# Weighing a head group's samples on GpSimd without the wait for VectorE's one-hot

### Which function is being tuned?

```python
K = einsum('bmd,ed->bme', k, Wk) + bk          # B = 4 batches, M = 154, D = 128
V = einsum('bmd,ed->bme', v, Wv) + bv
off = ...                                      # H = 16 heads, NK = 5 points each, Q = 512
loc_x = mod(ref + off + loc, sign_lens)
x0 = floor(ix); dx = ix - x0; i0 = x0; i1 = i0 + 1
sk = 0.5 * (w0 * gather(Kh, i0) + w1 * gather(Kh, i1))      # w0 = 1 - dx, w1 = dx
sv = 0.5 * (w0 * gather(Vh, i0) + w1 * gather(Vh, i1))
attn = softmax(einsum('bhqd,bhqkd->bhqk', Qh / sqrt(HD), sk))
ctx = einsum('bhqk,bhqkd->bhqd', attn, sv)
x = x + ctx @ Wo.T + bo
# then: top-4 of 32 experts, a dense attention, top-2 of 8 experts
```

### What does the change do?

The weighing of a head group's samples no longer waits for the one-hot that VectorE makes in the same step. It still waits for the weights and for the samples, which are all that it reads. Nothing else changes.

```diff
-            def weigh_values(q, half, g):
+            def weigh_values(q, half):
                 pool.wait_ge(s["coef_ready"], q + 1)
                 pool.wait_ge(s["vv_used"], NK * (q + 1))
-                pool.wait_ge(s["oh_main"], min(g + OH_LEAD + 1, ALL_STEPS))
                 mine = slice(half * QT * GH // 2, (half + 1) * QT * GH // 2)
                 w = coef[:, q % 2, mine].rearrange("p q k s -> p q (k s)").unsqueeze(2).to_broadcast([P, QT * GH // 2, HD, NK * 2])
                 v = vv[:, q % 3, mine].rearrange("p q c k s -> p q c (k s)")
                 pool.tensor_tensor(v, v, w, ALU.mult).then_inc(s["vw_ready"], 1)
...
                 if k == 3 and 1 <= q <= B * NG:
-                    weigh_values(q - 1, 0, g)
+                    weigh_values(q - 1, 0)
                 if k == 4 and 1 <= q <= B * NG:
-                    weigh_values(q - 1, 1, g)
+                    weigh_values(q - 1, 1)
```

### What does the profiler show before the change?

How to read it: one execution, slowest core, us unless ns; L and a number is a source line. 1 busy time by engine, 2 the same in 40 slices (tenths; PEclk the granted TensorE clock), 3 DMA queues, 4 the chain that set the end, 5 groups by cost and what they waited for, 6 DMA issues and landing times.

```text
span 931.4 us, 13749 instructions
## 1 busy us (share of the span) xinstructions
PE 628.5 (67%) x3899; PEld 394.3 (42%) x3927; DVE 598.3 (64%) x1499; ACT 418.9 (45%) x906; POOL 423.6 (45%) x441
## 2 busy tenths in 40 slices
PE   4588888788782736999347276778752214999991
PEld 2243343344341415989123133434321113887880
DVE  2777898888986893787246248877546675343343
ACT  2386978769891323555212144444321011443442
POOL 3317544678686882000568843553200003556541
PEclk9998998989996567999667589998755556999996
DMA  5697986557750133554261110000030000111115
GB/s 158 216 312 236 335 275 209 196 195 230 256 201 14 60 105 96 160 143 132 60 226 29 30 34 7 12 1 11 1 113 0 1 0 20 41 37 44 41 35 144
DMA packets 82753, 102.83 MB, mean 110 GB/s; under 512 B 11317, under 2 KB 66169, under 8 KB 82298
## 3 DMA queue, kind: packets, MB, share of 16 engines
q1 hardware_dynamic: 58618, 80.04, 26.3%
q0 software_dynamic: 6592, 13.51, 4.8%
q10 hardware_dynamic: 17472, 8.39, 3.1%
HBM read 82.25 MB, written 19.66 MB: 109 GB/s over the span
## 4 chain that ended last, share of the span: by engine, by line
PE 37%; DVE 27%; ACT 10%; POOL 9%; issue 8%; DMA 4%; another core or an unknown queue 2%; SPq 1%; ACTq 0%; DVEq 0%; POOLq 0%
POOL xs L612 5%; PE PS L2009 4%; DVE nmx L1340 3%; PE PS L1987 3%; PE PS L1992 3%; PE PS L1918 2%; DVE oh L1200 2%; PE PS L2000 2%; ACT oh L811 2%; PE PS L1890 2%; PE PS L1724 2%; PE PS L1892 2%; PE PS L1817 2%; POOL yb L651 2%
## 5 line engine op out<-in xcount | busy, mean ns | idle before, releaser
L651 POOL DMA_INDIRECT yb<-ys,yrow x64 | 61.6, 962 | 115.5 <-DMA ys<-y 93.4
L612 POOL DMA_INDIRECT xs<-xn,row x64 | 80.8, 1263 | 18.6 <-issue 13.6
L717 POOL DMA_INDIRECT xg<-xrows,tok x39 | 37.5, 961 | 108.8 <-DVE tok L1549 97.3
L1200 DVE TENSOR_SCALAR oh<-oh,pcol 128x2048 bf16<-128x2048 bf16 x80 | 70.2, 878 | 14.1 <-DMA oh<-index 12.6
L1719 PE MATMUL PS<-oh,T 128*128 128x512 bf16 x212 | 63.9, 406 | 18.3 <-ACT oh L812 15.1
L1724 PE MATMUL PS<-oh,T 128*32 128x512 bf16 x960 | 71.9, 408 | 0.5 <-issue 0.4
L1340 DVE TENSOR_REDUCE nmx<-PS 128x4 f32<-128x616 f32 x64 | 48.7, 793 | 30.0 <-remote 14.5
L811 ACT ACTIVATE oh<-oh,pcol 128x512 bf16<-128x512 bf16 x80 | 57.8, 722 | 15.1 <-DMA oh<-index 15.1
L607 POOL TENSOR_TENSOR vv<-vv,coef 128x640 f32<-128x640 f32 x32 | 47.6, 1490 | 25.1 <-DVE oh L1200 24.4
L812 ACT ACTIVATE oh<-oh,pcol 128x512 bf16<-128x512 bf16 x80 | 57.8, 722 | 2.6
L722 POOL DMA_INDIRECT zrows<-yo,dst x39 | 38.6, 989 | 44.2 <-DVE yo L1572 39.4
(11 more groups left out here) (370 smaller groups left out, 1758.9 us busy)
## 6 DMA issues: line engine op xcount, KB each, us to landing
oh<-index SPq DMA_DIRECT2D x80, 512.0 KB
oh<-index SPq DMA_DIRECT2D x80, 128.0 KB
x<-xs SPq DMA_DIRECT2D x96, 64.0 KB, 1.9
ys<-y ACTq DMA_DIRECT2D x48, 128.0 KB, 2.2
w0r<-in_w SPq DMA_DIRECT2D x8, 384.0 KB, 5.5
xs<-nil SPq DMA_DIRECT2D x8, 256.0 KB
wg1r<-in_wg SPq DMA_DIRECT2D x1, 2048.0 KB
wu1r<-in_wu SPq DMA_DIRECT2D x1, 2048.0 KB
```

What stands on the lines that cost most here:

```text
L612: pool.indirect_dma_start(xs[:], bass.IndirectOffsetOnAxis(ap=row0[:, QT * b + t, k:k + 1], axis=0), xn1[:, b % 2, t, :], None).then_inc(s ...
L651: pool.indirect_dma_start(yb[:, b % 2, t, k, :], None, ys[:], bass.IndirectOffsetOnAxis(ap=yrow0[:, QT * b + t, k:k + 1], axis=0))\
L1200: dve.tensor_scalar(main, main, pcol[:, 0:1], None, ALU.is_equal).then_inc(s["oh_main"], 1)
```

### How fast was the old version?

| what | us |
| --- | --- |
| median of 3 runs | 924.6 (923.34 to 936.1) |
| the profiled execution | 933.25, span 931.4 |
| busy: PE, VectorE, ScalarE, GpSimd | 628.5, 598.3, 418.9, 423.6 |
| VectorE busy in 60:120, 120:180, 180:240, 240:300 | 48.78, 52.80, 53.20, 48.04 |
| GpSimd busy in the same stretches | 32.53, 29.61, 44.06, 45.75 |
| granted clock in the same stretches | 0.94, 0.91, 0.91, 0.87 |
| one-hot of VectorE (L1200), 80 times: shortest, median, longest | 0.660, 0.753, 2.248 |

### Did it help?

Slower: a run takes 1.3% more time than it did.

The kernel became slower. Over 41 runs of each the medians are 939.05 us after and 928.59 us before; the ratio is 1.0128, with a 95% interval of 1.0105 to 1.0152, so the change costs 11.9 us, between 9.7 and 14.1 us. The profiled execution of after took 931.65 us (span 929.8), a little less than the profiled one of before (933.25). Yet its sampling stage was the longer one: from the last weighing to the end of the span it took 622.8 us, and the profile of before 632.7 us. So the profiles are compared stage by stage, and not by their spans.

What follows compares the result with a forecast made beforehand. The prediction took VectorE and the PE-ScalarE ring to set the sampling stage's pace, with GpSimd mostly waiting. From 924.6 us it subtracted 1.3 us and added 2.4 us of overlaps, giving 925.7 us, range 918 to 934 us.

Steps and rivals of the forecast that it cites:

- The mechanism: Sampling stage: when a weighing meets a one-hot, the later waits for the other; one such one-hot took 1.57 us.
- term of the sum: The time before, 924.6 us, less 1.3 us gained on GpSimd's chain, plus 2.4 us of added overlaps: 925.7 us.
- The count of overlaps: Sampling stage: five waits between 0.7 and 2.2 us become overlaps of 0.5 to 1.25 us; longer waits cost nothing.
- The term for what is added: Sampling stage: weighings meeting one-hots add 3.6 us on VectorE, of which 2.4 us lie on the chain.
- the share on the chain: Sampling stage: perhaps two thirds of VectorE's added 3.6 us lie on the chain, so 2.4 us.
- The gain of 1.3 us: Around 197 us, GpSimd behind with scatters queued: removing a 1.29 us wait between one-hot and weighing shortens the chain.

### Why was the prediction wrong?

I forecast no measurable change: 925.7 us from 924.6 us, with a range of 918 to 934 us. It came to 939.05 us, 1.28% above before. The chance of 0.93 for within 2% held, the range did not. Some of the distance is the base: 924.6 us was the median of three runs, and 41 runs gave 928.59 us. From there the forecast of 1.1 us more would be 929.7 us, and 9.4 us are still missing.

**The main cause** is that VectorE, which sets the pace of the sampling stage, is held up by GpSimd's multiplications of the samples with their weights (the weighings). Without the wait GpSimd's two halves of 1.45 us start as soon as the weights exist, and run while VectorE has one-hots and products of two SBUF operands to do. The 80x512 operation on `dxf` took 1.81 us and not 0.69 us, one-hots up to 1.82 us where they had taken 0.75 us, and three bf16 products 3.57 us and not 2.32 us: 8.4 us more on VectorE in all, 4.4 us of it on one-hots. The last weighing began at 307.0 us, and at 298.7 us before. With the weighing cut to one eighth (0.35 us each) the kernels without and with the wait reached their last weighing at 295.1 and 295.0 us. With little to overlap, the wait makes no difference to the end of the stage. The sum on VectorE is not the price, though: with the wait kept for the second half alone it grew by 1.7 us only, and the stage by 7.5 us.

**The mechanism was foreseen, but only for one partner.** The prediction said that a one-hot which begins beside a GpSimd operation waits for its end, and the traces bear that out. It then counted only one-hots. The operation on `dxf`, which reads two SBUF tiles, behaves the same, at two places with 1.12 us each, and so do the bf16 products of the table. These 4.0 us (2.24 and 1.76) stood in no term of the sum. The Trainium skill, in the page "SBUF — State Buffer", section "Who interferes with whom", says that VectorE and GpSimd share one pair of SBUF ports under an exclusive lock, and that VectorE contends for it in its two-port modes and also when both inputs are in SBUF, while a reduction never does. The traces agree: beside a weighing a reduction (of `vv` into `ctok`) takes 1.47 us, and a product with one input in PSUM (`pk`) 0.41 us, both as ever.

**The count of overlaps was the step that failed.** The term for what is added, 3.6 us on VectorE and 2.4 us in the time, was too small. The prediction took each wait alone and called every wait above 2.2 us free, since a weighing of 1.45 us would be over before the one-hot began. The first such wait in the middle of the stage, of 2.43 us at 129.30 us, was therefore priced at nothing. It cost 1.12 us on `dxf` and 0.59 us on the one-hot. The first of these comes from the first half alone: it now begins before the operation on `dxf`, and with the wait kept for the second half `dxf` took 1.81 us as well. The second comes from the pair: without the wait the second half follows the first at once, both together occupy 3.35 us, and the one-hot runs into the second; with the wait kept for the second half that one-hot took 0.73 us. The estimate of 3.6 us on VectorE was less than half of the 8.4 us that the trace shows.

**Whether the share on the chain was right stays open.** Two thirds of the overlaps were to count. In the profiles the stage became 8.3 us longer. Up to 2.7 us of these are a step in which TensorE kept a granted clock of 1.00 in the profile of before (1.13 us for four matmuls), but ran at 0.50 to 0.53 in each of the other kernels, with the wait or without (2.02 to 2.08 us). That leaves 5.6 to 8.3 us beside the 8.4 us on VectorE, two thirds or all of it. As the sum on VectorE and the end of the stage went apart in the experiments, this does not bear the share out.

**The gain of 1.3 us did not come.** It was to arise at 197 us, where GpSimd was behind. The 1.29 us that the prediction placed between the one-hot and the weighing were GpSimd's idle time; from the end of the one-hot to the start of the weighing only 0.17 us passed. GpSimd did start its weighing earlier there, and the one-hot beside it became 1.67 us long where it had been 0.74 us. More generally the freed time was given back one instruction later: GpSimd's wait for the reduction of the products rose from 12.0 to 43.3 us.

**Which half it is.** With the wait kept for the first half only, the kernel took 0.9975 of before (0.9923 to 1.0027); kept for the second half only, 1.0040 (0.9994 to 1.0086). The last weighings began at 301.7 and 306.2 us. In the stage it is the first half, free of its wait, that does most of the harm, and two of its meetings are with the `dxf` operation, by which VectorE prepares the next batch. Neither half alone shows the 1.28% of both in the times. That both halves free are worse than the sum is argued from the trace (back to back they hold up two operations in a row) and not shown.

**What stays open.** The runs put the loss at 9.7 to 14.1 us; the two profiles find 5.6 to 8.3 us of it in the sampling, depending on how much of the clock's 2.7 us is taken off. The rest was not located. Behind the sampling, one stretch of the second attention took 30.2 us at a granted clock of 0.87 and 37.6 us at 0.54 with nearly the same number of matmuls (70 and 71), and one profile of each kernel can't tell whether the change makes the slow form more frequent. With the weighing cut to an eighth the times of the two kernels, 0.9975 and 0.9897 of before, also leave room for a difference of about 0.8%. So the overlap is shown as the cause of the stage's longer time, and not as that of the whole loss in time.

### What carries over to other kernels?

A wait that no data needs can be a schedule: before removing one, list what the other engine will be running in the time that is freed, and mark every operation there that such an overlap can hold up (here those with two SBUF inputs and the one-hots), not only the one that the wait names. Price such a removal by pairs of operations, and look at what the wait kept apart, as two halves that run back to back can hold up two operations in a row. Time that an engine off the critical path gets back is worth nothing when its next instruction waits for the pacing engine, and costs something when it slows that engine down.

### What did the runs show of the hardware?

- A VectorE operation on 80 partitions and 512 elements (0.69 us) was held to 1.81 us by a GpSimd multiplication of 1.50 us that had begun 0.24 us earlier, and ended 0.55 us after it. After it came the one-hot at 1.33 us, beside the second multiplication, and ended 0.55 us after that one. The operation on `dxf` had itself pushed the second multiplication back: the pair took 3.35 us, where two take 2.9 us. In this row of four the two engines took turns by whole instructions.
- After an idle time of 2.5 us TensorE's granted clock differed between runs of the same order of work: four 128x256 matmuls took 1.13 us at a granted clock of 1.00 in one profile and 2.02 to 2.07 us at 0.50 to 0.53 in four others, and the step with them 5.32 us and 8.03 to 8.09 us. In two profiles a stretch with 71 matmuls in both took 37.6 us at a granted clock of 0.54 and 31.6 us at 0.79.
